# Embedding sums moved from VectorE to ScalarE, sample-wise rounds respaced, one x_other slot filled earlier

## The chip, the cores and the metric

The kernel runs on one core of one Trainium2 chip. The metric is the device time of one launch in microseconds (us). A core has TensorE (PE in the profile, its weight loads PEld), VectorE (DVE), ScalarE (ACT), GpSimd (POOL, which here issues the gathers) and SyncE (SP, which here issues plain DMAs). Each engine runs its own list of instructions in order; they meet only at semaphores.

## The reference

A recommendation model. For each of 1024 samples, 32 embedding rows of 64 numbers are gathered from 32 tables. From them come 32 embedding sums and, for each of the 496 pairs of features, a bilinear form; both go, with 16 dense numbers, into a three-layer perceptron.

```python
z = jnp.sum(x, axis=-1)                       # (1024, 32): the embedding sums
outer = einsum('bpd,pde,bpe->bp', x[:, II], kernels, x[:, JJ])   # 496 pairs i < j
h = concat([z, outer, dense_ctx])
y = relu(relu(h @ W_top1 + b_top1) @ W_top2 + b_top2) @ W_top3
```

## The kernel before

**Blocks, pairs, units.** The samples go through in 4 blocks of 256. Features are handled two at a time: a *pair* is features 2m and 2m+1 of one block, 16 pairs a block, 64 in all (pair n of the program, counted through the blocks, highest m first). For each pair GpSimd gathers four pieces (2 features x 2 halves of 128 samples) into `x_nat` (samples on partitions, line 352). TensorE transposes it (line 492), VectorE copies the result to `x2` (features on partitions, line 429) and reduces `x_nat` over each feature's 64 numbers to `x_sums` (line 434). When a block has all 16 pairs, TensorE transposes `x_sums` ("embedding sums", line 561) and ScalarE copies it twice to the perceptron's input (lines 385 and 386). The next pair's transpose waits for those copies, since both use the PSUM tile `xt_ps`.

The bilinear forms are cut into 64 *units* a block (the program's supers; unit s of 256 in all). TensorE multiplies `x2` by the kernels into one of three PSUM slots `t_ps`, and VectorE multiplies the result by the other feature. Two units are a *round*, 32 rounds a block.

**Two kinds of rounds.** In 24 rounds of a block ("T" below) the product lies with features on partitions, and TensorE sums it into `z_ps` with selector matrices (line 542), three rounds in one batch. In the 8 rounds of `NAT_ROUNDS` (line 54) the product lies with samples on partitions (`prod_nat`, line 450), and ScalarE sums it by 16 accumulating copies for each unit, 64 numbers each (line 400), into `z_nat`. A profile shows such a copy as two records, ACTIVATE and ACTIVATION_READ_ACCUMULATOR. `prod_nat` has two slots, so VectorE's sample-wise product waits until ScalarE has summed the one two before it. At the end of 16 rounds (a generation) TensorE adds `z_nat` into `z_ps` (line 553) and ScalarE copies `z_ps` out (line 406); the first sums of the next generation wait for that copy.

**x_other.** Four units of a block (its 4th, 16th, 36th and 64th; "inner" units) need a feature pair on the upper partitions. ScalarE copies it there (line 380), for up to two inner units ahead, as `O_SLOTS = 2`.

**The order of the work.** One list, `plan`, is written at build time (lines 205 to 250) by a clock of assumed costs, and TensorE, VectorE and ScalarE each walk it in order, taking their own items. It places a pair each 5.0 us of that clock, a "reduce" (the 16 accumulating copies of a unit) two units behind its unit, and an "other" copy up to `OTHER_LEAD = 3` units ahead of the inner unit. A gather waits for the slot of eight pairs before: for its transpose and for its embedding sums (`s_xsum`).

**The tail.** After the last unit the three layers run on TensorE.

Of the kernel before, what the change touches and what calls it, by code (L numbers as in the profile page):

```python
# [4 lines left out]
PART = 128  # L5
B = 1024
F = 32
D = 64
# [8 lines left out]
CHUNKS = W // PART  # L17
# [33 lines left out]
Z_TILES = GENS * SUB + 1  # L51
LAST_Z = Z_TILES - 1

NAT_ROUNDS = [3, 6, 9, 11, 18, 21, 25, 28]
K_CHUNK = 8
K_CHUNKS = UNITS // K_CHUNK
TILES_A_CHUNK = 2 * K_CHUNK
# [27 lines left out]

for _rnd in NAT_ROUNDS:
    _units = round_units(_rnd)
# [16 lines left out]
def build(nc, ids, tables, kmat, dense_t, w1, b1, w2, b2, w3, out):  # L104
    fp32, i32 = mybir.dt.float32, mybir.dt.int32
    ALU = mybir.AluOpType
    RELU, COPY = mybir.ActivationFunctionType.Relu, mybir.ActivationFunctionType.Copy
# [3 lines left out]
    NAT_SLOTS = 2  # L111
    X_SLOTS = 8
    X_BLOCKS = 2
    O_SLOTS = 2
    N1, N2 = H1 // PART, H2 // PART
    OTHER_LEAD = 3
    SUM_LAG = 3
    K_AHEAD = 2
    NAT_LAG = 2
# [2 lines left out]
    with ExitStack() as ctx:  # L122
        def sb(name, shape, dt=fp32):
            return ctx.enter_context(nc.sbuf_tensor(name, shape, dt))
# [11 lines left out]
        x_nat = sb("x_nat", [PART, X_BLOCKS, CHUNKS, F * D])  # L136
# [3 lines left out]
        ident = sb("ident", [PART, PART])  # L140
        SEL0 = ROWS - 2
        select = sb("select", [PART, SEL0 + ROWS])
        x_sums = sb("x_sums", [PART, 2, CHUNKS, F])
        b1_sb = sb("b1_sb", [PART, N1])
        b2_sb = sb("b2_sb", [PART, N2])
# [16 lines left out]
        s_gather = [sem(f"gathered{n}") for n in range(X_SLOTS)]  # L162
# [8 lines left out]
        s_xsum = sem("embedding_sums_done")  # L171
        s_xsumt = sem("embedding_sums_transposed")
# [7 lines left out]
        GATHERED = 16 * 2 * CHUNKS  # L180
# [3 lines left out]

        T_ROUNDS = [g for g in range(BLOCKS * ROUNDS) if g % ROUNDS not in NAT_ROUNDS]
        BATCHES = []
        for gen in range(ALL_GENS):
            here = [g for g in T_ROUNDS if g // ROUNDS_A_Z == gen]
            BATCHES += [here[k:k + A_BATCH] for k in range(0, len(here), A_BATCH)]
        T_SUPERS = [s for s in range(BLOCKS * S) if s // A_ROUND % ROUNDS not in NAT_ROUNDS]  # L190
        NAT_SUPERS = [s for s in range(BLOCKS * S) if s // A_ROUND % ROUNDS in NAT_ROUNDS]
        ALL_INNER = [s for s in range(ALL_S) if SUPERS[s % S][0][1] is None]

        def pair_m(n):
            return n // NF, NF - 1 - n % NF
# [161 lines left out]
        @block.scalar  # L357
        def _(act):
            act.dma_start(ids_all[:, 0:CHUNKS * F], ids[:, 0:CHUNKS * F]).then_inc(s_ids[0], 16)
            act.wait_ge(s_ids[0], 16)  # L360
            act.dma_start(ids_all[:, CHUNKS * F:], ids[:, CHUNKS * F:]).then_inc(s_ids[1], 16)

            def evict(q):
                layer, h, n = LAYERS[q]
                act.wait_ge(s_layer, q + 1)
                if layer == 3:
                    nc.scalar.copy(y_sb[0:1, cols(h)], bank(q)[ROWS * h:ROWS * h + 1, :]).then_inc(s_hact, 1)
                else:
                    bias, dst = (b1_sb, h1_sb) if layer == 1 else (b2_sb, h2_sb)
                    nc.scalar.activation(dst[:, n, cols(h)], bank(q), RELU, bias=bias[:, n:n + 1]).then_inc(s_hact, 1)  # L370

            for what, n in plan:
                if what == "other":
                    b, k = n // S, ALL_INNER.index(n)
                    a = SUPERS[n % S][0][0]
                    act.wait_ge(s_x2, pairs_needed(n) - 1)
                    if k >= O_SLOTS:

                        act.wait_ge(s_t, ALL_INNER[k - O_SLOTS] + 1)
                    nc.scalar.copy(x_other[D:PART, k % O_SLOTS, :, :], x2_of(b)[0:D, a + 1:a + 2 * SUB:2, :])\  # L380
                        .then_inc(s_other, 1)
                elif what == "embedding sums":
                    act.wait_ge(s_const, 6)
                    act.wait_ge(s_xsumt, n + 1)
                    nc.scalar.copy(z_sb[0:F, LAST_Z, block_cols(n)], xt_ps[0:F, 0:W])
                    nc.scalar.copy(z_sb[D:D + F, LAST_Z, block_cols(n)], xt_ps[0:F, 0:W]).then_inc(s_zout, 1)
                elif what == "reduce":
                    rnd, c = n // A_ROUND, n % A_ROUND
                    gen, q = rnd // ROUNDS_A_Z, NAT_SUPERS.index(n)
                    act.wait_ge(s_prod, n + 1)  # L390
                    if gen >= 2:

                        act.wait_ge(s_zps, gen - 1)
                    for r in range(2):
                        for k in range(2 * A_ROUND):
                            for e in range(2):
                                at = r * HB + k * PART + e * D
                                row = ROWS * (2 * (k // SUB) + r) + 2 * (rnd % ROUNDS_A_Z) + e
                                part = prod_nat[:, q % NAT_SLOTS, at:at + D]
                                last = nc.scalar.activation(part, part, COPY,  # L400
                                                            accum_out=z_nat[:, gen % 2, c, k % SUB, row:row + 1])
                    last.then_inc(s_nat, 1)
                elif what == "nat sums":
                    b, gen = n // GENS, n % GENS
                    act.wait_ge(s_zps, n + 1)
                    nc.scalar.copy(z_sb[:, gen * SUB:gen * SUB + SUB, block_cols(b)],  # L406
                                   z_ps[:, :].rearrange("p (j b) -> p j b", b=W)).then_inc(s_zout, 1)
                elif what == "layer 1":
                    act.wait_ge(s_small, 48)
                    for q in range(0, N1, 2):  # L410
                        evict(q)
            for q in range(N1, len(LAYERS), 2):
                evict(q)

        @block.vector
        def _(dve):
# [7 lines left out]
            for what, s in plan:  # L424
                if what == "pair":
                    b, m = pair_m(s)
                    slot = s % X_SLOTS
                    dve.wait_ge(s_xt, s + 1)
                    nc.vector.tensor_copy(x2_of(b)[:, m, :], xt_ps[:, 0:W]).then_inc(s_x2, 1)  # L429
                    if b > 1:  # L430

                        dve.wait_ge(s_xsumt, b - 1)
                    dve.wait_ge(s_gather[slot], GATHERED * (s // X_SLOTS + 1))
                    nc.vector.tensor_reduce(x_sums[:, b % 2, :, 2 * m:2 * m + 2],  # L434
                                            x_nat[:, b % X_BLOCKS, :, 2 * D * m:2 * D * m + 2 * D]
                                            .rearrange("p c (f d) -> p c f d", d=D),
                                            mybir.AxisListType.X, ALU.add).then_inc(s_xsum, 1)
                if what != "unit":
                    continue
                b, units = s // S, SUPERS[s % S]  # L440
                dve.wait_ge(s_t, s + 1)
                if s in NAT_SUPERS:
                    q = NAT_SUPERS.index(s)
                    if q >= NAT_SLOTS:

                        dve.wait_ge(s_nat, q - NAT_SLOTS + 1)
                    at = PART * round_units(s // A_ROUND % ROUNDS)[0][1]
                    view = lambda t: t.rearrange("p (r e) -> p r e", r=2)
                    xj = x_nat[:, b % X_BLOCKS, s % A_ROUND, at:at + HB].unsqueeze(1).broadcast_to([PART, 2, HB])
                    nc.vector.tensor_tensor(view(prod_nat[:, q % NAT_SLOTS, :]), view(t_ps[:, s % T_SLOTS, :]), xj,  # L450
                                            ALU.mult).then_inc(s_prod, 1)
                    continue
                q = T_SUPERS.index(s)
                if q >= P_SLOTS:

                    dve.wait_ge(s_sum, (q - P_SLOTS) // A_ROUND + 1)
                dst = prod[:, q % P_SLOTS, :].rearrange("p (r j b) -> p r j b", r=2, b=W)
                src = t_ps[:, s % T_SLOTS, :].rearrange("p (r j b) -> p r j b", r=2, b=W)
                if units[0][1] is None:
                    a = units[0][0]  # L460
                    xj = x2_of(b)[:, a:a + 2 * SUB, :].rearrange("p (j r) b -> p r j b", r=2)
                    nc.vector.tensor_tensor(dst, src, xj, ALU.mult).then_inc(s_prod, 1)  # L462
                else:
                    for at, m, step, n in runs([m for _, m in units]):
                        xj = x2_of(b)[:, m:m + step * (n - 1) + 1:step, :].unsqueeze(1).broadcast_to([PART, 2, n, W])
                        last = nc.vector.tensor_tensor(dst[:, :, at:at + n, :], src[:, :, at:at + n, :], xj, ALU.mult)  # L466
                    last.then_inc(s_prod, 1)
# [231 lines left out]
```

## Time and profile before

| | us |
|---|---|
| median of three runs (lowest, highest) | 482.53 (482.45, 483.3) |
| the profiled execution, its own time | 481.61 |
| its span, first to last instruction | 479.8 |
| granted TensorE clock, mean | 0.993 of full |
| PE busy | 427.9 |
| DVE busy | 346.5 |
| ACT busy | 269.9 |
| POOL busy | 242.3 |

The rows of the profile name an engine, a line of the kernel, the operation, the tile written and read, and a count. "Idle before" is the time its engine stood still just before, with what released it. A busy TensorE is not TensorE at its peak, since its matmuls overlap and their ends are modelled; so the steps between the starts of its matmuls are read too. The blocks are found in the trace by the first inner unit of each: unit 67 starts at 133.33 us, unit 131 at 233.56, unit 195 at 332.14, and the last inner unit, 255, at 420.79.

### The profile page before, as it was taken

What the parts mean: (1) busy time and instruction counts of PE and PEld (TensorE: products, weight loads), DVE (VectorE), ACT (ScalarE), POOL (GpSimd) and SP (SyncE); (2) the same over time, 40 slices, a digit from 0 to 9 for tenths busy, and PEclk for the clock granted to TensorE, in tenths of its full rate; (3) what the DMA queues carried; (4) which work ended last, traced back from release to release, by engine and by line L of the source; (5) the groups of instructions that cost most, each with busy time, mean ns of one, the idle gap of its engine ahead of it and who ended that gap; (6) DMA issues with size and microseconds to landing.
All of it is one profiled execution on the core that took longest, in us unless ns stands there. A gap on an engine that the chain in (4) does not pass through costs nothing.

```text
span 479.8 us, 9307 instructions
## 1 busy us (share of the span) xinstructions
PE 427.9 (89%) x2880; PEld 232.5 (48%) x2880; DVE 346.5 (72%) x397; ACT 269.9 (56%) x2088; POOL 242.3 (50%) x261
## 2 busy tenths in 40 slices
PE   0268999899899798999999899999997999999997
PEld 0154456454664454545554555556544655444432
DVE  2266898898879786998888788898986688821011
ACT  1006891668539933967099719691799088910101
POOL 6777777777777777777777777760000000000000
PEclk9999999999999999999999999999998999989999
DMA  4344343112213111111111111110000000000000
GB/s 159 114 135 137 119 155 84 29 25 53 69 49 94 27 29 28 25 30 26 29 28 26 29 27 27 30 27 1 0 3 1 1 2 1 1 1 0 0 0 2
DMA packets 12211, 19.50 MB, mean 41 GB/s; under 512 B 5089, under 2 KB 5217, under 8 KB 12162
## 3 DMA queue, kind: packets, MB, share of 16 engines
q0 software_dynamic: 8192, 8.40, 8.1%
q1 hardware_dynamic: 3682, 10.36, 6.5%
q8 instruction: 24, 0.39, 0.3%
q10 hardware_dynamic: 288, 0.13, 0.2%
q14 instruction: 25, 0.20, 0.1%
HBM read 18.88 MB, written 0.00 MB: 39 GB/s over the span
## 4 chain that ended last, share of the span: by engine, by line
PE 54%; ACT 19%; DVE 11%; issue 10%; POOL 5%; DMA 1%; DVEq 0%; ACTq 0%; POOLq 0%
PE t_ps L523 18%; ACT prod_nat L400 18%; PE z_ps L542 14%; DVE prod L466 6%; PE t_ps L511 5%; POOL x_nat L352 5%; PE t_ps L595 4%; DVE prod_nat L450 4%; PE t_ps L608 3%; PE xt_ps L492 2%; PE z_ps L553 2%; PE xt_ps L595 2%; PE t_ps L525 2%; DVE x_sums L434 1%; DVE x L429 1%
## 5 line engine op out<-in xcount | busy, mean ns | idle before, releaser
L400 ACT ACTIVATE prod_nat<-prod_nat 128x64 f32<-128x64 f32 x1024 | 244.7, 241 | 73.4 <-DVE prod_nat L450 73.3
L352 POOL DMA_INDIRECT x_nat<-in_tbl,ids_all x256 | 241.8, 945 | 78.9 <-issue 73.8
L466 DVE TENSOR_TENSOR prod<-t_ps,x 128x1024 f32<-128x1024 f32 x176 | 206.2, 1216 | 18.4 <-PE t_ps L525 15.9
L523 PE MATMUL t_ps<-x,k_sb 64*128 64x256 f32 x768 | 197.2, 394 | 20.1 <-DVE prod_nat L450 7.6
L400 ACT ACTIVATION_READ_ACCUMULATOR prod_nat<-prod_nat 128x1 f32 x1024 | 191.5, 187 | 0.0
L525 PE MATMUL t_ps<-x,k_sb 64*128 64x256 f32 x704 | 182.0, 395 | 0.0
L523 PEld LDWEIGHTS t_ps<-x,k_sb 64*128 64x128 f32 x768 | 137.9, 190 | 71.0 <-issue 59.9
L525 PEld LDWEIGHTS t_ps<-x,k_sb 64*128 64x128 f32 x704 | 126.3, 190 | 0.0
L450 DVE TENSOR_TENSOR prod_nat<-t_ps,x_nat 128x1024 f32<-128x1024 f32 x64 | 76.8, 1218 | 17.4 <-PE t_ps L511 11.3
L542 PE MATMUL z_ps<-prod,select 128*32 128x512 f32 x768 | 89.3, 598 | 0.0
L511 PE MATMUL t_ps<-k_sb,x 64*128 64x512 f32 x256 | 67.8, 619 | 3.9 <-DVE prod L466 1.9
L429 DVE COPY x<-xt_ps 128x256 f32<-128x256 f32 x64 | 26.8, 419 | 38.9 <-PE xt_ps L492 38.9
L492 PE MATMUL xt_ps<-ident,x_nat 128*128 128x128 f32 x128 | 28.7, 307 | 23.6 <-DMA x_nat<-in_tbl,ids_all 20.3
L542 PEld LDWEIGHTS z_ps<-prod,select 128*32 128x32 f32 x768 | 21.7, 110 | 55.1 <-issue 38.2
L406 ACT COPY z_sb<-z_ps 128x512 f32<-128x512 f32 x8 | 4.7, 585 | 69.0 <-PE z_ps L553 69.0
L492 PEld LDWEIGHTS xt_ps<-ident,x_nat 128*128 128x128 f32 x128 | 13.5, 145 | 53.2 <-issue 39.1
L511 PEld LDWEIGHTS t_ps<-k_sb,x 64*128 64x128 f32 x256 | 21.9, 185 | 24.8 <-issue 22.4
L477 DVE TENSOR_SCALAR k_sb<-t_ps,b_sb 128x512 f32<-128x512 f32 x5 | 3.8, 751 | 40.1 <-PE t_ps L595 22.9
L434 DVE TENSOR_REDUCE x_sums<-x_nat 128x4 f32<-128x256 f32 x64 | 26.2, 409 | 0.0
L462 DVE TENSOR_TENSOR prod<-t_ps,x 128x1024 f32<-128x1024 f32 x16 | 19.5, 1222 | 6.0 <-PE t_ps L525 5.7
L380 ACT COPY x_other<-x 64x512 f32<-64x512 f32 x16 | 9.6, 615 | 16.2 <-DVE x L429 16.0
L525 PE MATMUL t_ps<-x_other,k_sb 64*128 64x256 f32 x64 | 18.2, 405 | 0.0
(40 smaller groups left out, 119.5 us busy)
## 6 DMA issues: line engine op xcount, KB each, us to landing
k_sb<-in_kmat SPq DMA_DIRECT2D x16, 512.0 KB, 3.3
x_nat<-in_tbl,ids_all POOLq DMA_INDIRECT x256, 2.4
w_sb<-in_w SPq DMA_DIRECT2D x4, 256.0 KB
w_sb<-in_w SPq DMA_DIRECT2D x1, 512.0 KB
w_sb<-in_w SPq DMA_DIRECT2D x2, 128.0 KB
z_sb<-in_dense_t SPq DMA_DIRECT2D x2, 64.0 KB
ids_all<-in_ids ACTq DMA_DIRECT2D x1, 96.0 KB, 3.7
ids_all<-in_ids ACTq DMA_DIRECT2D x1, 32.0 KB, 1.7
```

The source lines that it names most:

```text
L352: nc.gpsimd.indirect_dma_start(x_nat[:, b % X_BLOCKS, c, D * f:D * f + D], None, tables[f], bass.IndirectOffsetOnAxis(ap=ids_all[:, at:at ...
L400: last = nc.scalar.activation(part, part, COPY, accum_out=z_nat[:, gen % 2, c, k % SUB, row:row + 1])
L429: nc.vector.tensor_copy(x2_of(b)[:, m, :], xt_ps[:, 0:W]).then_inc(s_x2, 1)
L434: nc.vector.tensor_reduce(x_sums[:, b % 2, :, 2 * m:2 * m + 2], x_nat[:, b % X_BLOCKS, :, 2 * D * m:2 * D * m + 2 * D] .rearrange("p c (f ...
L450: nc.vector.tensor_tensor(view(prod_nat[:, q % NAT_SLOTS, :]), view(t_ps[:, s % T_SLOTS, :]), xj, ALU.mult).then_inc(s_prod, 1)
L466: last = nc.vector.tensor_tensor(dst[:, :, at:at + n, :], src[:, :, at:at + n, :], xj, ALU.mult)
L492: last = nc.tensor.transpose(xt_ps[:, c * PART:c * PART + PART], x_nat[:, b % X_BLOCKS, c, 2 * D * m:2 * D * m + 2 * D], ident[:, :])
L511: last = nc.tensor.matmul(t_ps[:, s % T_SLOTS, HB * r:HB * r + HB], x2_of(b)[rows, a, samples], k_sb[rows, k * PART:k * PART + HB], start= ...
L523: nc.tensor.matmul(t_ps[:, s % T_SLOTS, j * W:j * W + W], k_sb[0:D, at], x2_of(b)[0:D, a, :], start=True, stop=True)
L525: last = nc.tensor.matmul(t_ps[:, s % T_SLOTS, HB + j * W:HB + j * W + W], k_sb[D:PART, at], second, start=True, stop=True)
L542: last = nc.tensor.matmul(z_ps[ROWS * c:ROWS * c + ROWS, :], selector(k), prod[:, q % P_SLOTS, c % 2 * HB:c % 2 * HB + HB], start=opens, s ...
L595: last = nc.tensor.matmul(bank(q + r), w1_sb[:, zt, (n + r) * PART:(n + r) * PART + PART], z_sb[:, zt, cols(h)], start=False, stop=(gen == ...
```

## The change

The four parts: the embedding sums become four accumulating copies of ScalarE for each pair (with a scratch output `x_junk` of two slots) in place of one reduction on VectorE; the eight sample-wise rounds move to other places; `x_other` has one slot in place of two; and its copy may stand up to eight units ahead of its inner unit. The number of rounds of each kind stays.

```diff
-NAT_ROUNDS = [3, 6, 9, 11, 18, 21, 25, 28]
+NAT_ROUNDS = [2, 6, 9, 13, 16, 20, 23, 26]
...
-    O_SLOTS = 2
+    O_SLOTS = 1
...
-    OTHER_LEAD = 3
+    OTHER_LEAD = 8
...
+        x_junk = sb("x_junk", [PART, 2, CHUNKS, 2, D])
...
             for what, n in plan:
-                if what == "other":
+                if what == "pair":
+                    b, m = pair_m(n)
+                    act.wait_ge(s_gather[n % X_SLOTS], GATHERED * (n // X_SLOTS + 1))
+                    if b > 1:
+                        act.wait_ge(s_xsumt, b - 1)
+                    if n > 1:
+                        act.wait_ge(s_xsum, n - 1)
+                    for c in range(CHUNKS):
+                        for f in range(2 * m, 2 * m + 2):
+                            last = nc.scalar.activation(x_junk[:, n % 2, c, f % 2, :],
+                                                        x_nat[:, b % X_BLOCKS, c, D * f:D * f + D], COPY,
+                                                        accum_out=x_sums[:, b % 2, c, f:f + 1])
+                    last.then_inc(s_xsum, 1)
+                elif what == "other":
...
                     nc.vector.tensor_copy(x2_of(b)[:, m, :], xt_ps[:, 0:W]).then_inc(s_x2, 1)
-                    if b > 1:
-                        dve.wait_ge(s_xsumt, b - 1)
-                    dve.wait_ge(s_gather[slot], GATHERED * (s // X_SLOTS + 1))
-                    nc.vector.tensor_reduce(x_sums[:, b % 2, :, 2 * m:2 * m + 2],
-                                            x_nat[:, b % X_BLOCKS, :, 2 * D * m:2 * D * m + 2 * D]
-                                            .rearrange("p c (f d) -> p c f d", d=D),
-                                            mybir.AxisListType.X, ALU.add).then_inc(s_xsum, 1)
```

Around the second block's start and middle, the list of the changed kernel reads (T units as u, sample-wise units as N, inner units as I, P a pair, S a round's sums, R a unit's reduce, O a copy to x_other, NS a generation's sample-wise sums, E the embedding sums):

```
I67 N68 N69 P24 u70 R68 O79 u71 R69 u72 u73 u74 [S32 S33 S35] P25 u75 P26 N76 N77 u78 R76 I79 R77 u80 P27 u81
N82 [S36 S37 S39] P28 N83 u84 R82 u85 R83 u86 u87 P29 u88 u89 N90 [S40 S42 S43] P30 O99 N91 u92 R90 u93 R91
P31 u94 u95 N96 N97 u98 [S44 S46 S47] NS2 E1 R96 P32 I99 R97 u100 P33 u101 u102 u103 N104 P34 N105 u106
[S49 S50 S51] R104 P35 u107 R105 u108 u109 N110 N111 P36 u112 R110 u113 R111 u114 u115 N116 [S53 S54 S56] P37
N117 P38 u118 R116 O127 u119 R117 u120 u121 u122 P39 O131 u123 u124 [S57 S59 S60] P40 u125 u126 I127 u128 ...
```

## Rows read from the trace of the kernel before

**Rows 1.** Windows by block: length, busy us and count of PE, PEld, DVE, ACT, POOL; PEclk.

```profile
133.30:233.50 100.20, 93.63 (x697) 52.76 (x696) 86.84 (x102) 65.91 (x521) 75.82 (x81) 1.00 0.16 38
233.50:332.10 98.60, 93.84 (x696) 52.52 (x694) 85.91 (x100) 65.86 (x521) 67.07 (x72) 1.00 0.12 25
332.10:420.80 88.70, 83.01 (x604) 46.10 (x602) 71.79 (x68) 65.44 (x519) 0.00 (x0) 0.98 0.01 1
```

**Rows 2.** Timeline of PE in an undisturbed stretch, 271 to 287 us.

```profile
271.83 0.39 PE L561 MATMUL xt_ps<-ident,x_sums 128*32 128x128 f32 x2
273.20 0.30 PE L492 MATMUL xt_ps<-ident,x_nat 128*128 128x128 f32 x1 [0.97 <-ACT z_sb L386]
...
274.50 0.38 PE L523 MATMUL t_ps<-x,k_sb 64*128 64x256 f32 x1
...
275.37 0.38 PE L523 MATMUL t_ps<-x,k_sb 64*128 64x256 f32 x1
...
276.33 0.44 PE L492 MATMUL xt_ps<-ident,x_nat 128*128 128x128 f32 x2
276.70 0.48 PE L523 MATMUL t_ps<-x,k_sb 64*128 64x256 f32 x1
...
279.49 2.78 PE L542 MATMUL z_ps<-prod,select 128*32 128x512 f32 x24
282.20 1.16 PE L553 MATMUL z_ps<-ident,z_nat 128*128 128x128 f32 x8
...
284.47 1.88 PE L511 MATMUL t_ps<-k_sb,x 64*128 64x512 f32 x8
286.19 0.38 PE L523 MATMUL t_ps<-x,k_sb 64*128 64x256 f32 x1
```

**Rows 3.** Timelines of PE and DVE where rounds 9 and 11 meet, last block.

```profile
365.39 0.45 PE L523 MATMUL t_ps<-x,k_sb 64*128 64x256 f32 x1 [2.68 <-DVE prod_nat L450]
...
364.02 1.22 DVE L450 TENSOR_TENSOR prod_nat<-t_ps,x_nat 128x1024 f32<-128x1024 f32 x1 [2.59 <-ACT prod_nat L400]
```

**Rows 4.** Waits, PE for ACT's x_other; and the last of them on PE's timeline.

```profile
PE t_ps L523 <- ACT x_other L380: 4.6, 3, 2.0
...
420.79 0.45 PE L523 MATMUL t_ps<-x,k_sb 64*128 64x256 f32 x1 [2.05 <-ACT x_other L380]
```

**Rows 5.** Timeline of PE, 386 us on: two T units on end in the last block.

```profile
386.16 0.45 PE L523 MATMUL t_ps<-x,k_sb 64*128 64x256 f32 x1
...
387.29 0.45 PE L523 MATMUL t_ps<-x,k_sb 64*128 64x256 f32 x1
```

**Rows 6.** Groups by line: VectorE's reduction of a pair, ScalarE's accumulating and other copies.

```profile
L400 ACT ACTIVATE prod_nat<-prod_nat 128x64 f32<-128x64 f32 x1024 | 244.7, 241 | 73.4 <-DVE prod_nat L450 73.3
L434 DVE TENSOR_REDUCE x_sums<-x_nat 128x4 f32<-128x256 f32 x64 | 26.2, 409 | 0.0
L400 ACT ACTIVATION_READ_ACCUMULATOR prod_nat<-prod_nat 128x1 f32 x1024 | 191.5, 187 | 0.0
L380 ACT COPY x_other<-x 64x512 f32<-64x512 f32 x16 | 9.6, 615 | 16.2 <-DVE x L429 16.0
```

**Rows 7.** The chain of waits, 252 to 260 us: 32 records, 16 accumulating copies; then DVE's timeline.

```profile
255.31 3.81 ACT prod_nat L400 x32
...
268.16 0.41 DVE L434 TENSOR_REDUCE x_sums<-x_nat 128x4 f32<-128x256 f32 x1
268.48 3.48 DVE L466 TENSOR_TENSOR prod<-t_ps,x 128x1024 f32<-128x1024 f32 x3
```

**Rows 8.** Timeline of POOL at pairs 15 and 63's last gathers; PE at pair 15's transpose.

```profile
81.51 0.94 POOL L352 DMA_INDIRECT x_nat<-in_tbl,ids_all  x1 [0.30 <-issue]
...
321.27 0.94 POOL L352 DMA_INDIRECT x_nat<-in_tbl,ids_all  x1 [0.30 <-issue]
...
87.01 0.44 PE L492 MATMUL xt_ps<-ident,x_nat 128*128 128x128 f32 x2
```

**Rows 9.** DMA issues of the page: the gathers, us from issue to landing.

```profile
x_nat<-in_tbl,ids_all POOLq DMA_INDIRECT x256, 2.4
```

More of the change, by code:

```diff
@@ L426, in _ @@
                     b, m = pair_m(s)
-                    slot = s % X_SLOTS
                     dve.wait_ge(s_xt, s + 1)
                     nc.vector.tensor_copy(x2_of(b)[:, m, :], xt_ps[:, 0:W]).then_inc(s_x2, 1)
-                    if b > 1:
-                        dve.wait_ge(s_xsumt, b - 1)
-                    dve.wait_ge(s_gather[slot], GATHERED * (s // X_SLOTS + 1))
-                    nc.vector.tensor_reduce(x_sums[:, b % 2, :, 2 * m:2 * m + 2],
-                                            x_nat[:, b % X_BLOCKS, :, 2 * D * m:2 * D * m + 2 * D]
-                                            .rearrange("p c (f d) -> p c f d", d=D),
-                                            mybir.AxisListType.X, ALU.add).then_inc(s_xsum, 1)
                 if what != "unit":
```

## The prediction

> **What bounds the kernel now.** I read the windows first, block by block. TensorE is busy 93.6 of 100.2 us in the second block, 93.8 of 98.6 in the third, 83.0 of 88.7 in the last, at full clock in the first two of these; VectorE stands at 86.8, 85.9 and 71.8, ScalarE at 66 [rows 1]. So TensorE sets the pace, VectorE is close behind, ScalarE has a third free. But busy TensorE is not TensorE at its peak, so I price its own work from steps between starts in an undisturbed stretch [rows 2]: a T unit 0.87 (274.50 to 275.37), a sample-wise unit 0.86 (284.47 to 286.19 for two), a batch of sums 2.71, a pair 0.37, a generation's sample-wise sums about 1.0 of their 1.16, the embedding sums until the next pair 1.37 (0.97 of it waiting for ScalarE's copies). A change of kind adds 0.1 (275.37 to 276.33 is 0.96). A block: 48 x 0.87 + 16 x 0.86 + 8 x 2.71 + 16 x 0.37 + 2 x 1.0 + 1.37, with some 40 changes of kind, makes 90.6 us. Unit 195 to unit 255 leaves out the block's last units with their sums (8.2 by these prices) and 14 more pairs (0.47 each with the change of kind): 75.8. Against 100.2, 98.6 and 88.7 [rows 1] the three stretches stand 9.6, 8.0 and 12.9 us above TensorE's own work.
>
> That excess is what a change can take. The timelines and the waits show three kinds. Where rounds 9 and 11 follow each other, the sample-wise product waits 2.59 us for ScalarE's sums, and TensorE stands 2.68 us behind it for a PSUM slot [rows 3]. TensorE waits for x_other three times, 4.6 us in all, 2.05 of it before the very last unit [rows 4]. And T units in a row step at 1.13 us and not 0.87, since VectorE's product steps at (3.48 - 1.22)/2 = 1.13 [rows 5, 7].
>
> **The change, part by part.**
> *VectorE.* 64 reductions go. One takes 409 ns [rows 6] and 0.32 us of the queue (268.16 to 268.48) [rows 7]: 20.5 us off VectorE, 5.1 a block, of which only what now stalls TensorE counts. I give it 1 us in each of the two middle blocks, inside the block estimate below; the ends are 0 and 5.1. In the last block only three pairs are left behind unit 195, so nothing.
> *ScalarE.* 256 accumulating copies come. The records overlap: 16 copies take 3.81 us, 0.238 each [rows 7], not 241 + 187 ns [rows 6]; so 0.95 us a pair, 15.3 a block, 61 in all. The operand is `x_nat` and not `prod_nat`, but shape, operation and memory are the same; ends 0.238 (hidden reading) and 0.428 (no overlap), I take 0.238. A block then asks of ScalarE 66 + 15.3 = 81 us [rows 1], under TensorE's 90.6. But it isn't even: from round 34 to round 58 lie 7 of the 8 sample-wise rounds: 14 x 3.81 + 14 pairs x 0.95 + two x_other copies (0.62 each) + 1.3 of small copies = 69 us, and TensorE's own work there is 68.6. ScalarE is full there.
> The Trainium skill ("ScalarE: Activation LUTs", section What ACT_TABLE_LOAD costs) gives an ACTIVATE with immediate operands 186 ns + 0.833 ns an element, back-to-back ones overlapping by 93 ns. For 64 elements that is 239 ns, and the trace agrees (241); the step by it, an estimate, would be 146 ns, the 256 copies 37 us and ScalarE not full. The row of 16 copies says 0.238, since an accumulator read follows each; the row decides.
> *The rounds.* The gaps between them, before 3, 3, 2, 7, 3, 4, 3 and 7 rounds, become 4, 3, 4, 3, 4, 3, 3 and 8. ScalarE's sums for one round are 2 x 3.81 = 7.6 us; at 90.6/32 us a round a gap of 2 is 5.7 us on TensorE, of 3 8.5, of 4 11.3. So the stall of rows 3 goes. What is late next I find by walking the second block, 0 being the start of unit 67. ScalarE starts R68 at 3.5 (product ready), R69 ends at 11.8 with x_other 79 between, P25 and P26 at 13.7, R76 and R77 fill 15.2 to 22.8, P27 and P28 to 24.8, R82 and R83 to 32.4, P29, P30 and x_other 99 to 35.0, R90 and R91 to 42.6. N97 wants VectorE at 40.6 and its slot is free at 42.6: 2 us, of which TensorE, three PSUM slots ahead and with a batch of sums to do, feels about 0.5. NS2 and E1 now end at 46.2; R96, P32 and R97 run to 54.8, P33 and P34 to 56.7, R104 and R105 with P35 to 65.3; N111 wants VectorE at 62.8 and waits 2.5, and unit 114 stands 2.1 us on TensorE, and with the two small ones before and one after it 3.6 in all. R116 and R117 run into the gap of eight rounds and end at 84, where ScalarE has time. So a block takes 90.6 + 3.6, and some 2 us of small steps that VectorE still makes: 96.
> *x_other.* The copies get ten us of lead and one slot. O67 (and its likes 131 and 195) stands before unit 59 and waits until TensorE has done unit 63, since the slot holds unit 63's data: ScalarE stands for up to 8 us with two pairs' sums and NS1's copy behind it. This lies in the eight-round gap, where no reduce is due, so it costs TensorE nothing; if its cover went, 8 us a block would come onto ScalarE's 81. The others read a unit that is long done. The 2.05 us at the end and the rest of the 4.6 go.
> *The gathers.* A gather waits for the sums of eight pairs before, 40 us of gathers earlier, and now ScalarE may be 10 us late with them; that still fits. But gathers bound the first block: pair 15's last starts at 81.51 [rows 8] and lands 2.4 later [rows 9], 83.9, and TensorE takes it at 87.01. No more than 3.1 us can be had before there. Pair 63's lands at 323.7, TensorE will want it at about 328, so it does not bind.
>
> **The sum.** First block: 2.3 of the 3.1 us, and nothing behind it, since E0 and NS0 make ScalarE wait among close rounds. Second block 100.2 - 96 = 4.2, third 98.6 - 96 = 2.6. Last block: 75.8 + 3.5 for T units at VectorE's step (as in rows 5) = 79.3, so 9.4 off 88.7. In all 18.5. The tail is the same. The profiled execution took 481.61 (1.8 beside its span), 0.9 under the median of 482.53: 481.6 - 18.5 = 463.1 by the one, 464.0 by the other; I say 463.
>
> **The rivals.**
> *B, ScalarE's queue keeps half of it.* If each of the three-round gaps costs what the close rounds cost now (2.7 us, rows 3), a middle block has 8.1 for my 3.6 and stands at 100.7, 0.5 and 2.1 above now; of 2.3 + 9.4 there remain 9.1, and the time is 473. For it: ScalarE is full for 69 us on end. Against: the walk finds two stalls of that size.
> *C, slower: ScalarE becomes the bound.* It works its list in order, and stands for what TensorE has not yet done: up to 8 us for the one x_other slot, 5.5 for each of two NS and for E1 where a reduce stands behind them, 24 in all. If none of this lies in its free time, a block is 81 + 24 = 105, 4.8 and 6.4 over the two middle blocks, and 3 over the last (14 pairs fewer: 92 against 88.7); the first is held by the gathers as now: 481.6 + 14 = 496. It decides from 19 us of such standing a block (100.2 - 81). For it: the waits are new or sit on a fuller queue. Against: the long one falls in the eight-round gap.
> The Trainium skill ("ScalarE: Activation LUTs", section Rules for kernel authors) says to do additions on VectorE and not on ScalarE; the trace agrees on the price (0.32 against 0.95 us a pair). By that rule the outcome would be B or C.
> *D, all of it.* VectorE's 5.1 us free a block take away its small steps too and ScalarE's stalls vanish: 91.6 a block, 77 in the last: 2.3 + 8.6 + 7.0 + 11.7 = 29.6: 452. Pair 63 at 323.7 then begins to bind. Against: the last block has no reductions to lose.
> *E, nothing.* The excess moves from ScalarE's waits to VectorE's steps of 1.13 us: T units would hold TensorE as before, 482. Against: VectorE loses 5 us a block.
>
> **How the numbers follow.** The forecast has 0.62 (its own range 456 to 470), B 0.16, C 0.08, D 0.09, E 0.05. From 452 to 476 lie the forecast, nearly all of B and some of D: 0.8. A measurement of this kernel tells 0.2%, one us, from no change. Faster: forecast, B and D, 0.87. E gives 0.04 to the same, and 0.01 with C to slower, 0.09.
>
> **What would show it.** ScalarE busy 331 us, VectorE 326 or less, with `x_junk` at 0.238 a copy. The first starts of units 67, 131, 195 and 255 at about 131, 227, 323 and 402. No wait of TensorE for x_other at the last unit. Waits of the sample-wise product for ScalarE, about 2 us each, at the three-round gaps and not at one place. I am wrong if ScalarE's copies step at more than 0.3, if TensorE stands at the pair behind the embedding sums for ScalarE, or if GpSimd waits for `s_xsum`.

## The result and the profile after

The changed kernel takes 471.18 us at the median of four runs (468.88 to 471.89), the kernel before 482.58: a ratio of 0.9753 (95% interval 0.9716 to 0.9789). It is faster by 11.4 us; the forecast was 463 (452 to 476), a gain of 19.5. The sign and the range held, the size was too large by 8 us. The profiled execution took 471.75, its span 469.7.

The first starts of the four blocks' inner units, and with them the length of each stretch (us, from TensorE's timeline):

| stretch | before | after | change | forecast |
|---|---|---|---|---|
| start to unit 67 | 133.33 | 134.91 | +1.6 | -2.3 |
| unit 67 to 131 | 100.2 | 98.6 | -1.6 | -4.2 |
| unit 131 to 195 | 98.6 | 96.4 | -2.2 | -2.6 |
| unit 195 to 255 | 88.7 | 82.5 | -6.2 | -9.4 |
| unit 255 to the end | 59.0 | 57.3 | -1.7 | 0 |
| span | 479.8 | 469.7 | -10.1 | -18.5 |

The windows of the changed kernel by block, to be held against [rows 1] (length; busy us and count of PE, PEld, DVE, ACT, POOL; PEclk; DMA share; GB/s):

```profile
134.90:233.50 98.60, 94.94 (x697) 53.28 (x696) 80.62 (x83) 84.35 (x673) 74.51 (x80) 0.98 0.19 39
233.50:329.90 96.40, 93.67 (x695) 52.46 (x694) 80.37 (x82) 83.48 (x665) 67.48 (x72) 1.00 0.15 26
329.90:412.40 82.50, 82.22 (x603) 45.25 (x604) 68.69 (x63) 69.37 (x551) 0.00 (x0) 1.00 0.01 1
412.40:469.70 57.30, 52.96 (x162) 21.47 (x158) 8.00 (x10) 5.29 (x8) 0.00 (x0) 1.00 0.00 1
```

VectorE has fallen from 87 to 81 us in a middle block, ScalarE risen from 66 to 84. In the last block TensorE is busy 82.2 of 82.5 us. The second block's clock is 0.98 and no longer 1.00.

The groups by line (busy us, mean ns of one, then the idle time before) show the new copies at the price of the old ones in [rows 6], 241 ns and overlapped; four of them take 0.95 us in the chain of waits:

```profile
L416 ACT ACTIVATE prod_nat<-prod_nat 128x64 f32<-128x64 f32 x1024 | 244.7, 240 | 15.0 <-DVE prod_nat L457 14.7
L385 ACT ACTIVATE x_junk<-x_nat 128x64 f32<-128x64 f32 x256 | 61.4, 241 | 24.2 <-DMA x_nat<-in_tbl,ids_all 24.1
```

```profile
99.24 0.95 ACT x_junk L385 x8
100.20 2.43 ACT prod_nat L416 x21
```

The waits (us in total, times, longest) of the kernel before were, beside [rows 4]:

```profile
DVE prod_nat L450 <- ACT prod_nat L400: 6.1, 5, 2.6
PE t_ps L523 <- DVE prod_nat L450: 7.6, 9, 2.7
```

and those of the changed kernel are:

```profile
ACT x_other L396 <- PE t_ps L532: 11.7, 3, 4.3
...
DVE prod_nat L457 <- ACT prod_nat L416: 7.9, 8, 2.2
...
PE t_ps L530 <- DVE prod_nat L457: 4.5, 4, 2.0
```

No line of TensorE waiting for x_other is left, and the matmuls of line 530 step on into the last unit (412.38) without a gap:

```profile
412.17 0.38 PE L530 MATMUL t_ps<-x,k_sb 64*128 64x256 f32 x1
...
412.38 0.38 PE L530 MATMUL t_ps<-x,k_sb 64*128 64x256 f32 x1
```

ScalarE stands 11.7 us for the one x_other slot, three times. But the sample-wise product still waits for ScalarE, 7.9 us where it was 6.1, in eight places instead of five. TensorE stands behind it four times: 0.26 and 1.95 us in the first block, 1.56 in the second, 0.78 in the third (301.74), none in the last. The three longer ones are at the same place of their block, at units 50, 114 and 178: they wait for the slot that the second product of the block's round 23 has to free. The two longest make up 3.5 of the 4.5 us. The first of them, in the first block (VectorE, then TensorE; behind them the windows around both):

```profile
104.12 1.23 DVE L457 TENSOR_TENSOR prod_nat<-t_ps,x_nat 128x1024 f32<-128x1024 f32 x1 [2.23 <-ACT prod_nat L416]
```

```profile
105.50 0.45 PE L530 MATMUL t_ps<-x,k_sb 64*128 64x256 f32 x1 [1.95 <-DVE prod_nat L457]
...
106.00 0.38 PE L530 MATMUL t_ps<-x,k_sb 64*128 64x256 f32 x1
...
106.22 0.55 PE L530 MATMUL t_ps<-x,k_sb 64*128 64x256 f32 x1
...
106.63 0.76 PE L530 MATMUL t_ps<-x,k_sb 64*128 64x256 f32 x1
```

```profile
90.00:100.00 10.00, 8.75 (x68) 4.80 (x70) 7.09 (x8) 8.32 (x66) 7.57 (x8) 1.00 0.16 28
100.00:110.00 10.00, 7.79 (x44) 4.59 (x40) 7.77 (x9) 10.00 (x85) 7.56 (x9) 0.83 0.18 28
110.00:120.00 10.00, 10.00 (x82) 5.92 (x80) 7.50 (x9) 9.95 (x80) 7.56 (x9) 1.00 0.23 53
190.00:200.00 10.00, 10.00 (x73) 5.02 (x72) 8.65 (x10) 10.00 (x85) 7.56 (x9) 1.00 0.15 29
200.00:210.00 10.00, 8.12 (x54) 4.64 (x55) 8.07 (x8) 10.00 (x86) 7.56 (x9) 0.83 0.15 26
```

ScalarE is at 10.00 of 10.00 in both bad windows: this is the full queue of the forecast. Ahead of each, ScalarE had stood for TensorE, for the copy of a generation's z tile (line 422) and, in the first block, for the embedding sums' transpose (line 401):

```profile
82.76 0.59 ACT L422 COPY z_sb<-z_ps 128x512 f32<-128x512 f32 x1 [2.86 <-PE z_ps L560]
...
94.55 0.36 ACT L401 COPY z_sb<-xt_ps 32x256 f32<-32x256 f32 x1 [1.65 <-PE xt_ps L568]
...
181.63 0.59 ACT L422 COPY z_sb<-z_ps 128x512 f32<-128x512 f32 x1 [2.68 <-PE z_ps L560]
```

In both bad windows the granted clock is 0.83. The second stall, in the second block, on TensorE's timeline: after the stall the matmuls first step at the full clock (203.93 to 204.14, 0.21 us), then at half of it (205.48 to 205.90, 0.42), the 1.2 GHz level; in the first block the steps double from 106.22 on:

```profile
203.63 0.45 PE L530 MATMUL t_ps<-x,k_sb 64*128 64x256 f32 x1 [1.56 <-DVE prod_nat L457]
203.64 0.48 PE L532 MATMUL t_ps<-x,k_sb 64*128 64x256 f32 x1
203.93 0.38 PE L530 MATMUL t_ps<-x,k_sb 64*128 64x256 f32 x1
203.96 0.38 PE L532 MATMUL t_ps<-x,k_sb 64*128 64x256 f32 x1
204.14 0.38 PE L530 MATMUL t_ps<-x,k_sb 64*128 64x256 f32 x1
...
205.09 0.58 PE L530 MATMUL t_ps<-x,k_sb 64*128 64x256 f32 x1 [0.32 <-DVE prod L473]
205.10 0.65 PE L532 MATMUL t_ps<-x,k_sb 64*128 64x256 f32 x1
205.48 0.63 PE L530 MATMUL t_ps<-x,k_sb 64*128 64x256 f32 x1
205.55 0.63 PE L532 MATMUL t_ps<-x,k_sb 64*128 64x256 f32 x1
205.90 0.63 PE L530 MATMUL t_ps<-x,k_sb 64*128 64x256 f32 x1
```

A mean of 0.83 over 10 us is 1.7 us of TensorE's work lost at each place. The kernel before had the same two things, behind the close rounds of the last block and behind the last wait for x_other:

```profile
360.00:370.00 10.00, 6.94 (x46) 4.91 (x48) 6.97 (x6) 10.00 (x86) 0.00 (x0) 0.85 0.00 1
420.00:430.00 10.00, 9.21 (x25) 4.38 (x26) 2.04 (x2) 1.30 (x3) 0.00 (x0) 0.83 0.01 2
```

That is where the tail's 1.7 us come from. The Trainium skill ("TensorE: Matmul & The Clock Gate", section Part 1: The HAM clock gate) says that the default state is throttled and that activity releases it; these windows agree as far as they go, with 1.00 again from 110 us on, where TensorE is busy 10.00 of 10.00 us.

### The profile page after: what moved, and what is told of

It is laid out like the page before. It is cut to its first block, busy times and chain, and to the rows that moved or that the text cites. A ratio compares the mean times of both kernels' runs of the same rounds, so it can differ in the third digit from the quotient of the medians.

```text
span 469.7 us, 9786 instructions
## 1 busy us (share of the span) xinstructions
PE 428.6 (91%) x2880; PEld 232.6 (50%) x2880; DVE 326.2 (69%) x333; ACT 332.7 (71%) x2600; POOL 242.7 (52%) x261
## 4 chain that ended last, share of the span: by engine, by line
PE 70%; ACT 10%; issue 7%; DVE 7%; POOL 5%; DMA 1%; DVEq 0%; ACTq 0%; POOLq 0%
PE t_ps L530 26%; PE z_ps L549 17%; PE t_ps L518 10%; ACT prod_nat L416 8%; POOL x_nat L353 5%; PE t_ps L602 4%; DVE prod L473 4%; PE t_ps L615 3%; PE xt_ps L499 3%; PE t_ps L532 2%; PE z_ps L560 2%; DVE prod_nat L457 2%; ACT x_junk L385 2%; PE xt_ps L602 2%; DVE x L444 1%
## 5 line engine op out<-in xcount | busy, mean ns | idle before, releaser
L385 ACT ACTIVATE x_junk<-x_nat 128x64 f32<-128x64 f32 x256 | 61.4, 241 | 24.2 <-DMA x_nat<-in_tbl,ids_all 24.1
L518 PE MATMUL t_ps<-k_sb,x 64*128 64x512 f32 x256 | 69.1, 630 | 1.7 <-issue 1.1
L385 ACT ACTIVATION_READ_ACCUMULATOR x_junk<-x_nat 128x1 f32 x256 | 47.8, 187 | 0.0
L518 PEld LDWEIGHTS t_ps<-k_sb,x 64*128 64x128 f32 x256 | 22.9, 190 | 22.3 <-issue 21.6
L469 DVE TENSOR_TENSOR prod<-t_ps,x 128x1024 f32<-128x1024 f32 x16 | 19.5, 1218 | 7.2 <-PE t_ps L532 7.2
L371 ACT ACTIVATE k_sb<-t_ps,b_sb 128x512 f32<-128x512 f32 x4 | 2.8, 688 | 25.0 <-PE t_ps L602 14.8
```

The costliest lines, as they stand in the source:

```text
L385: last = nc.scalar.activation(x_junk[:, n % 2, c, f % 2, :], x_nat[:, b % X_BLOCKS, c, D * f:D * f + D], COPY, accum_out=x_sums[:, b % 2, ...
L518: last = nc.tensor.matmul(t_ps[:, s % T_SLOTS, HB * r:HB * r + HB], x2_of(b)[rows, a, samples], k_sb[rows, k * PART:k * PART + HB], start= ...
```

## The experiments

Theory (*stalls*): the gain comes from TensorE's stalls behind ScalarE's queue, which the moved rounds and early copies remove; the embedding sums fill that queue and give part of it back. Rival (*relief*): the gain is VectorE's 20 us of relief. Ratios are against the kernel before, with 95% intervals. The runs were made in three sets with the kernel before in each (482.67, 482.91 and 482.49 us), so times of different sets can be held against each other to about half a microsecond.

### One part at a time

**rounds_only**

```diff
-NAT_ROUNDS = [3, 6, 9, 11, 18, 21, 25, 28]
+NAT_ROUNDS = [2, 6, 9, 13, 16, 20, 23, 26]
```

> The kernel before with only the sample-wise rounds moved. Theory (stalls): the changed kernel's gain comes from taking away TensorE's stalls at the close rounds 9 and 11 and at the x_other copies, and the embedding sums on ScalarE give part of it back by filling its queue. Then this part alone takes away the stall of 2.7 us per block at the close rounds with what follows it: 476 us (472 to 479). Rival (relief): the gain is VectorE's 20 us of relief; then this part alone gives under 2.5 us: 480 or more.

Measured: 471.55 us, ratio 0.9773 (0.9742 to 0.9804). This one line gives nearly the whole gain of the change, 11.1 us, and lies just below the range given (472 to 479), 4.5 us below the 476 for the close rounds' stalls: the waits for x_other and the half clock go too. Its waits for `prod_nat` are nearly gone, its clock is 1.000, and it has no line of TensorE waiting for x_other, though that part is as before:

```profile
DVE prod_nat L450 <- ACT prod_nat L400: 1.3, 2, 0.9
PE t_ps L523 <- DVE prod_nat L450: 1.3, 2, 0.7
```

**xother_only**

```diff
-    O_SLOTS = 2
+    O_SLOTS = 1
-    OTHER_LEAD = 3
+    OTHER_LEAD = 8
```

> The kernel before with only x_other in one slot and its copy up to eight units ahead. Theory (stalls): TensorE's waits for x_other (4.6 us by the waits view, 2.05 at the last unit) go, 477 us (475 to 479). Rival (relief): it gives only what the last unit waits, 480.5. A third, that the one slot makes ScalarE stand in the gap and costs as much as it gives: 482.

Measured: 478.16 us, 0.9906 (0.9881 to 0.9931). Alone it gives 4.5 us, as *stalls* had it, and no wait of TensorE for x_other is left; the one slot costs nothing that shows (ScalarE stands 15.7 us for it).

**sums_only** (the kernel before with the changed kernel's embedding sums)

```diff
+                if what == "pair":
+                    ...
+                        last = nc.scalar.activation(x_junk[...], x_nat[...], COPY, accum_out=x_sums[...])
...
-                    nc.vector.tensor_reduce(x_sums[...], x_nat[...], mybir.AxisListType.X, ALU.add)
```

> The kernel before with only the embedding sums on ScalarE. Theory (stalls): ScalarE's queue, already the cause of the stall at the close rounds, gets 0.95 us more per pair there: 484 us (480 to 490), no gain or slower. Rival (relief): VectorE's T units step faster and most of the change's 11 us is here: 475 or less.

Measured: 495.96 us, 1.030 (1.0255 to 1.0345): 13 us slower, beyond the range given. With the close rounds in place every wait behind ScalarE's queue grows (before: 6.1, 7.6 and 4.6 us), and the mean clock falls to 0.979:

```profile
DVE prod_nat L457 <- ACT prod_nat L416: 14.5, 7, 3.5
PE t_ps L530 <- DVE prod_nat L457: 14.3, 8, 3.3
PE t_ps L530 <- ACT x_other L396: 12.6, 6, 3.0
```

**rounds_xother** (the changed kernel with the sums back on VectorE: both diffs above on the kernel before)

> The changed kernel with the embedding sums back on VectorE. Theory (stalls): the stalls behind unit 49 (about 2 us and the half clock after it) and unit 113 go, since ScalarE is no longer full, and VectorE's 5 us a block cost less than that: 469 us (466 to 472), as fast as the changed kernel or faster. Rival (relief): VectorE's reductions come back onto TensorE's path: 476 or more.

Measured: 471.78 us, 0.9776 (0.9742 to 0.9809). At the upper end of what *stalls* gave, outside what *relief* gave: about the time of the changed kernel (471.18, and 469.42 in after_again below), and that of rounds_only to 0.2 us. So beside the moved rounds the early copy is worth nothing, and the sums on ScalarE 0.6 to 2.4 us.

**rounds_sums** (the changed kernel with x_other as before)

```diff
-    O_SLOTS = 1
+    O_SLOTS = 2
-    OTHER_LEAD = 8
+    OTHER_LEAD = 3
```

> The changed kernel with x_other as before (two slots, up to three units ahead): the rounds moved and the embedding sums on ScalarE. Theory: the early copy, worth nothing beside the moved rounds alone, is worth something beside a full ScalarE, since a late copy then stands behind reduces; the sums alone showed TensorE waiting 12.6 us for x_other. 475 us (473 to 478). Rival: the parts add up as they stand, and it is the changed kernel's time, 471 (470 to 472).

Measured: 470.57 us, 0.9751 (0.9718 to 0.9784). A miss for the theory: the early copy is worth nothing here either, and TensorE doesn't wait for x_other in this run. Reduces do still stand ahead of copies in ScalarE's list. But before the block's fourth inner unit (63, 191 and 255, the three where the kernel before waited) the last of them now belong to units ten and eleven back, not six and seven: `R244 R245 O255` here, `R248 R249 O255` before. That this is what lets the late copy come in time is read from the lists and not tested apart.

The stalls of the changed kernel are all there, with two slots of x_other:

```profile
PE t_ps L530 <- DVE prod_nat L457: 4.5, 4, 2.0
```

### Why the embedding sums give so little

**no_sums** (rounds and x_other changed; the embedding sums are left out, and with them the waits for them)

```diff
-                    nc.vector.tensor_reduce(x_sums[...], x_nat[...], mybir.AxisListType.X, ALU.add)
...
+            nc.vector.memset(x_sums[:, :, :, :], 0.0).then_inc(s_const, 1)
```

> The changed kernel's rounds and x_other with no embedding sums at all, on either engine (they are left out; zeros go to the perceptron in their place): what VectorE's relief is worth when nothing is paid for it. Theory: as much as the changed kernel with three slots, 464.5 (463.5 to 466), since ScalarE's share costs nothing once the slot waits are gone. Rival: ScalarE's share still costs something there: 462 or less. A third, that the relief is worth nothing and the third slot did it all: 470.

Measured: 465.06 us, 0.9628 (0.9602 to 0.9655). Against rounds_xother, VectorE's relief is worth 471.8 - 465.1 = 6.7 us, a third of the 20.5 that leave its queue. The changed kernel should have had them and has 0.6 to 2.4.

**three_slots** (the changed kernel)

```diff
-    NAT_SLOTS = 2
+    NAT_SLOTS = 3
```

> The changed kernel with three slots of prod_nat in place of two, so that VectorE's sample-wise product waits for ScalarE one unit later. Theory (slots): the embedding sums on ScalarE give about 5 us by VectorE's relief and lose as much where the product waits for a slot (7.9 us in 8 waits) and TensorE stands behind it, at half clock for some us after; with a third slot those waits and both clock dips go: 466 us (464.5 to 468). Rival (no relief): VectorE's relief is worth nothing, the stalls are bounded by ScalarE's rate and only move: 470 to 471.

Measured: 464.52 us, 0.9627 (0.9599 to 0.9655): faster than the kernel before by 18 us and than the changed kernel by some 5 to 7, and as fast as with no embedding sums at all. ScalarE is as busy as before (332.7 us in all), its clock record is 1.000, VectorE's wait for ScalarE is not among the waits any more, and of TensorE's there is left

```profile
PE t_ps L530 <- DVE prod_nat L457: 0.3, 1, 0.3
```

The two products that started 3.4 us apart in the changed kernel (100.68 and 104.12) now follow each other (VectorE's timeline, first block):

```profile
100.10 0.42 DVE L444 COPY x<-xt_ps 128x256 f32<-128x256 f32 x1
100.43 2.35 DVE L457 TENSOR_TENSOR prod_nat<-t_ps,x_nat 128x1024 f32<-128x1024 f32 x2
102.69 2.35 DVE L473 TENSOR_TENSOR prod<-t_ps,x 128x1024 f32<-128x1024 f32 x2
```

**rounds_three** (the control: rounds_only with the same line)

> The kernel before with the rounds moved, embedding sums on VectorE, and three slots of prod_nat: a control. Theory (slots): ScalarE isn't full there and its waits are 1.3 us in all, so the third slot changes nothing: 471.5 (470.5 to 472.5). Rival: the third slot is worth something whatever feeds it: 468 or less, and then it tells nothing of the embedding sums.

Measured: 470.76 us, 0.9754 (0.9726 to 0.9782). The third slot is worth 0.8 us at most where ScalarE isn't full; so its 5 us and more in the changed kernel are the embedding sums' stalls.

**free_queue** (the changed kernel with its two slots of `prod_nat`; three edits: a block's embedding sums are transposed and copied only behind a batch that ends at round 27 or later; ScalarE copies a generation's z tile behind the reduces that are due, by a list of its own, whose making is left out below; `x_other` has two slots)

```diff
-    O_SLOTS = 1
+    O_SLOTS = 2
...
-                    if summed < due:
+                    if summed < due and BATCHES[batches - 1][-1] % ROUNDS >= 27:
...
-            for what, n in plan:
+            for what, n in act_plan:
```

> The changed kernel with two slots of prod_nat as it is, but ScalarE's order freed: the block's embedding sums are transposed and copied out in the eight-round gap and not between close rounds, the copy of a generation's z tile comes behind the reduces that are already due, and x_other has two slots (without them the later embedding sums would lock up against the early copy). Theory (slots): ScalarE no longer stands for TensorE with reduces behind it, about 5 us a block: the stalls behind units 49 and 113 go, 467 us (465 to 469). Rival: ScalarE's plain rate over 24 rounds is the cause, not its standing: 470 to 471.

Measured: 465.31 us, 0.9642 (0.9614 to 0.967). Here `prod_nat` is buffered no more than in the changed kernel and ScalarE does as much (332.3 us busy); it only no longer stands for TensorE with reduces behind it. The second slot of x_other is not what does it: rounds_sums has two slots as well (with the late copy), and keeps the stalls. The product's wait for ScalarE is

```profile
DVE prod_nat L475 <- ACT prod_nat L434: 1.0, 2, 0.5
```

So it was not ScalarE's rate over 24 rounds that stalled the changed kernel, but its standing in a list that had no slack left: the embedding sums' transpose and the z copy amid close rounds. How much of it is the one and how much the other, no run tells apart.

**free_queue3** (the same with `NAT_SLOTS = 3`)

> The same with three slots of prod_nat. Theory (slots): little is left for the third slot, 465 to 467, within 1.5 us of the better of the two others. Rival: as much as both gains together, under 463.

Measured: 465.40 us, 0.9643 (0.9615 to 0.9671). The two cures are one cure; together they give no more.

**after_again**

> The changed kernel once more on the chip of the other two. Both theories: 469 to 472. By the stalls theory the time goes with the half clock behind the two stalls: a run at a mean granted clock of 1.00 has a span near 467, one at 0.993 near 469.7.

Measured: 469.42 us, 0.972 (0.9695 to 0.9744), on the chip of rounds_sums and no_sums. Over the ten runs of the changed kernel the span goes with the clock: 466.8, 466.9 and 466.8 at 1.00, 467.6 to 468.4 at 0.996, 469.7 and 469.8 at 0.993. So the half clock comes in some runs and not in others, and takes up to 3 us. Even without it the span is 4.3 us or more above that of three_slots (461.8 to 462.5); and it is 2.4 us or more below that of rounds_xother (469.3 to 469.7, all at 1.00). So the embedding sums on ScalarE do give something in the changed kernel, and the half clock, where it comes, takes it away.

## Why the prediction was right in sign and too large

**Held.** TensorE's own work was the bound, and the excess above it the thing to win. ScalarE's step was 0.238 us a copy (busy 332.7 us, forecast 331), not the estimate of 0.146 worked out from the Trainium skill ("ScalarE: Activation LUTs", section What ACT_TABLE_LOAD costs); VectorE stands at 326.2 (forecast 326). The close rounds' stall and the waits for x_other went; the wait for one x_other slot lay in the free gap. The gathers did not bind: GpSimd's waits for the sums are 1.8 us in all, 0.3 at most, as before. TensorE stands at the pairs behind the embedding sums for 3.2 us in all, as before (3.1). The walk found its stall: TensorE was to stand 2.1 us before unit 114, and stood 1.56 there (203.63), released by the sample-wise product, as forecast.

**The step that failed** is the sum's treatment of ScalarE's full list. In the first block I wrote "2.3 of the 3.1 us, and nothing behind it, since E0 and NS0 make ScalarE wait among close rounds". That wait was not priced, though its stall is the largest of all: VectorE stood 2.23 us for a slot, TensorE 1.95 at unit 50, the half clock behind it took 1.7, and the block came out 1.6 us later, not 2.3 sooner. That is 3.9 of the 8.4 us between forecast and measured span. With the third slot the same stretch takes 131.1 us, as forecast (131). But even so the gain isn't where it was put, before pair 15: its transpose starts at 86.53 in the changed kernel and 86.28 in three_slots, against 87.01 [rows 8]. In the second block the stall was priced (3.6, of which 1.56 came) but not the half clock behind it (1.7), and the block took 98.6, not 96.

Rival B, at 473, had the time nearly right, and named the cause, waits for ScalarE at three-round gaps. But it put 2.7 us at each such gap, and TensorE was held for more than 0.3 us at one gap of a block alone, ahead of round 23, by 1.95, 1.56, 0.78 and 0 us in the four blocks; so its number is near by chance.

**Three terms mis-sized.** *TensorE's own work in a middle block.* The list of the second block has 19 pairs and 60 changes of kind, not 16 and some 40; the same prices then make 93.6 us and not 90.6 (the third block, 18 pairs: 93.2). So the excess that a change could take was 6.6 and 5.4 us, not 9.6 and 8.0. The windows of three_slots, nearly without stalls, agree, 2 us above this for VectorE's small steps as the forecast had them:

```profile
131.10:226.80 95.70, 93.59 (x699) 52.41 (x698) 80.36 (x83) 84.41 (x673) 72.23 (x78) 1.00 0.19 41
226.80:322.00 95.20, 93.25 (x695) 52.30 (x695) 80.03 (x82) 83.41 (x665) 72.04 (x77) 1.00 0.14 28
```

That the third block took 96.4 for a forecast of 96 is therefore luck: some 3 us of own work that were left out stand where 3.6 us of stalls were priced, and of these 0.78 came.

*The last stretch* was put at 75.8 + 3.5 = 79.3 and took 82.5 with TensorE busy all but 0.3 us of it. Counted from the list (44 T units, 16 sample-wise ones, seven batches, three pairs, one generation, one transpose of the embedding sums, some 35 changes of kind) the same prices give 77, not 75.8. The steps between T units that follow each other, which show as busy, hold 4.0 us above 0.87 in the timeline, not 3.5; some 1.5 us stay open.

*VectorE's relief* was put at 1 us in each of the two middle blocks and at 0 in the last. Between rounds_xother and no_sums the four stretches up to unit 255 differ by 2.0, 2.0, 1.9 and 0.6 us; in the changed kernel the stalls hide most of it.

**The tail** was called the same and got 1.7 us, the half clock that the last wait for x_other had left behind.

**What the parts were worth** was not in the forecast, which gave each stall to one part. The moved rounds alone take 11 us. The early copy takes 4.5 alone and nothing beside them: both take away the same waits for x_other. The embedding sums cost 13 us in the old order, give 0.6 to 2.4 in the new one, and 6 to 7 once a product can wait a slot longer or ScalarE's list has no standing in it. Rival C (slower) came true only for that part in the old order.

## What to carry to other kernels

Work moved to an engine with a third of its time free was hidden here only where that engine was free: look for the longest stretch in which its list is full, and for what it must stand for inside that stretch. When such a list feeds a ring of buffers, one more slot can be worth more than the move itself. A stall of TensorE is to be priced with the half clock that may come behind it.

## What was not expected of the hardware

A stall of TensorE of 1.6 to 2.7 us was often followed, not at once but 0.7 us after its end at 105.50 and about 1.5 us after that at 203.63, by a stretch at half the granted clock (a mean of 0.83 over 10 us, matmul steps of 0.42 for 0.21). It does not come behind every such stall, and not in every execution of the same program: in the trace of after_again the same stall of the first block has it (0.66 from 105 to 110 us) and that of the second block, 1.54 us at 203.70, has not. Nor does the longer stall decide it. In sums_only TensorE stood 3.02 us for x_other, and the clock stayed whole:

```profile
337.73 0.45 PE L530 MATMUL t_ps<-x,k_sb 64*128 64x256 f32 x1 [3.02 <-ACT x_other L396]
```

```profile
337.00:342.00 5.00, 4.27 (x40) 3.59 (x44) 3.10 (x3) 2.27 (x10) 0.00 (x0) 1.00 0.00 0
342.00:347.00 5.00, 5.00 (x48) 2.99 (x38) 2.45 (x4) 1.71 (x12) 0.00 (x0) 1.00 0.01 2
```

What decides it, no run here shows.
